# A feed-forward stage re-cut into units of 1024 columns, with its transposes moved to the DMA engines

**Profile.** The page is one execution under the profiler, slowest core; times in us unless marked ns, Lnnn a source line. Parts: engine busy times, 40 slices in busy tenths (PEclk is TensorE's granted clock), DMA queues, the critical chain, the costliest instruction groups (busy, mean ns, idle before and its releaser), DMA issues. The chain is left out here.

```text
span 714.4 us, 15849 instructions
## 1 busy us (share of the span) xinstructions
PE 671.0 (94%) x4848; PEld 377.2 (53%) x4882; DVE 590.4 (83%) x1178; ACT 458.0 (64%) x730; POOL 418.0 (59%) x427
## 2 busy tenths in 40 slices
PE   4889999999999999958999999999999999999996
PEld 3556666665666656534545454545454545454452
DVE  3478888888888888746899999999999999999983
ACT  2366665565666666652768686868686767677663
POOL 3244555444444444123777777777777777777773
PEclk9999999999999999988899999999999999999999
DMA  7234544443443433130000000000000000000000
GB/s 245 79 100 145 162 141 132 132 150 116 134 132 132 132 118 113 50 118 0 16 17 29 15 29 15 29 15 29 19 25 29 15 29 15 29 15 29 16 31 29
DMA packets 45673, 50.14 MB, mean 70 GB/s; under 512 B 3664, under 2 KB 28240, under 8 KB 45392
## 3 DMA queue, kind: packets, MB, share of 16 engines
q1 hardware_dynamic: 44832, 48.25, 21.1%
q10 hardware_dynamic: 816, 1.57, 0.6%
HBM read 41.42 MB, written 8.39 MB: 70 GB/s over the span
## 5 line engine op out<-in xcount | busy, mean ns | idle before, releaser
L326 POOL TENSOR_TENSOR h<-PT,w_in 128x512 f32<-128x512 f32 x128 | 167.1, 1316 | 51.8 <-ACT PT L483 51.6
L488 ACT ACTIVATE h<-h,quant_h 128x1024 f32<-128x1024 f32 x64 | 70.1, 1141 | 104.1 <-DVE quant_h L948 104.1
L297 POOL TENSOR_TENSOR oL<-h,oH 128x512 fp32r<-128x512 f32 x32 | 43.2, 1349 | 157.5 <-ACT oH L381 157.5
L710 PE MATMUL ST<-w_up,v_side 128*128 128x512 bf16 x511 | 132.2, 381 | 0.1
L710 PE MATMUL S<-w_up,v_side 128*128 128x512 bf16 x480 | 125.5, 381 | 5.5 <-DVE PT L923 3.5
L375 ACT ACTIVATE PT<-ST 128x1024 f32<-128x1024 f32 x64 | 65.7, 1027 | 90.8 <-PE ST L576 90.4
L727 PE MATMUL Y<-w_down,hT 128*128 128x512 bf16 x511 | 116.1, 380 | 0.2 <-ACT hT L495 0.2
L932 DVE TENSOR_REDUCE peak_c<-h 128x1 f32<-128x512 f32 x128 | 87.0, 680 | 24.4 <-POOL h L326 24.4
L332 POOL TENSOR_SCALAR w_in<-h 128x1024 bf16<-128x1024 f32 x64 | 66.6, 1047 | 54.2 <-ACT h L488 54.2
L923 DVE SCALAR_TENSOR_TENSOR PT<-S,step_x,b_up 128x512 f32<-128x512 f32 x128 | 95.5, 746 | 2.1 <-PE S L710 0.7
L926 DVE SCALAR_TENSOR_TENSOR w_in<-ST,step_x,b_up 128x512 f32<-128x512 f32 x128 | 95.1, 743 | 1.2 <-PE ST L710 0.5
(11 more groups left out here) (99 smaller groups left out, 1177.6 us busy)
## 6 DMA issues: line engine op xcount, KB each, us to landing
h<-in_x SPq DMA_DIRECT2D x32, 256.0 KB, 2.7
w_in<-in_L_ffn_gate_w SPq DMA_DIRECT2D x32, 256.0 KB, 2.9
w_in<-in_L_ffn_val_w SPq DMA_DIRECT2D x32, 256.0 KB, 3.3
w_in<-in_L_ffn_out_w SPq DMA_DIRECT2D x32, 256.0 KB, 3.7
out<-y_out SPq DMA_DIRECT2D x32, 256.0 KB, 2.0
k_side<-in_ctx SPq DMA_DIRECT2D x32, 64.0 KB, 2.4
v_side<-in_ctx SPq DMA_DIRECT2D x32, 64.0 KB, 2.8
X<-in_L_xattn_Wc ACTq DMA_DIRECT2D x1, 1024.0 KB, 6.4
```

The lines of the kernel that those rows point to most:

```text
L326: pool.tensor_tensor(h[t.half][:, c, :], gate[:, c, :], val[:, c, :], ALU.mult).then_inc(h_ready, 1)
L488: act.activation(half_h, half_h, ACT.Identity, bias=ROUND, scale=quant_h[:, t.half:t.half + 1]).then_inc(hr_ready, 1)
L710: last = pe.matmul(B[c % 2], xqT[:, t.half, k * P:(k + 1) * P], w_up[:, part, k, c * 512:(c + 1) * 512], start=(k == 0), stop=(k == KD - 1))
```

**Timings so far.**

| What | Value |
|---|---|
| Median of 3 runs | 710.76 us |
| Profiled execution, its own time | 716.2 us |
| Span of the profiled execution | 714.4 us |
| TensorE busy over the span | 671.0 us (94%) |
| VectorE busy | 590.4 us (83%) |
| ScalarE busy | 458.0 us (64%) |
| GpSimd busy | 418.0 us (59%) |
| 540 to 680 us (feed-forward): TensorE, VectorE, ScalarE, GpSimd busy | 138.69, 129.44, 101.01, 107.84 of 140 us |
| The same stretch: DMA share, granted clock | 0.06, 1.00 |
| 180 to 320 us (attention with ternary weights): TensorE, VectorE busy | 127.56, 110.76 of 140 us |

**Computes.**

```python
def bit_linear(x, w, b):
    gamma_x = clip(max(abs(x), -1), 1e-05)
    scale_x = 127.0 / gamma_x
    x_q = clip(round(x * scale_x), -128, 127) / scale_x
    gamma_w = clip(mean(abs(w)), 1e-05)
    w_q = clip(round(w / gamma_w), -1, 1) * gamma_w      # ternary weights
    return x_q @ w_q.T + b

x = x + attention(layernorm(x), ctx, ctx) @ Wc.T + bc     # x: 32 x 128 x 512
g = silu(bit_linear(layernorm(x), gate_w, gate_b))        # 512 -> 2048
v = bit_linear(layernorm(x), val_w, val_b)                # 512 -> 2048
x = x + bit_linear(g * v, out_w, out_b)                   # 2048 -> 512
```

**Change tried.** Gate and value are now computed in units of 1024 columns, four to a tile, which take turns on three pairs of PSUM banks (the third pair was the two banks of the transposes). VectorE, ScalarE and GpSimd work on 1024 columns at a time too. The transposes of the quantized input, of the hidden row and of the ternary weights leave TensorE: SyncE issues DMA transposes from SBUF to SBUF, and ScalarE's copies from PSUM to SBUF fall away. The down-projection comes one tile later and alternates between two banks. One half of the last rounding step of the hidden row goes from GpSimd to ScalarE, the application of the second layer norm goes from VectorE to GpSimd, and the loops are written out. Of the diff, the core:

```diff
-        T = ctx.enter_context(nc.psum_tensor("T", [P, 512], fp32))
-        DEN = ctx.enter_context(nc.psum_tensor("DEN", [P, 512], fp32))
+        TD = ctx.enter_context(nc.psum_tensor("TD", [P, 2, 512], fp32))
+        T, DEN = TD[:, 0, :], TD[:, 1, :]
         O = ctx.enter_context(nc.psum_tensor("O", [P, 512], fp32))
         Y = ctx.enter_context(nc.psum_tensor("Y", [P, 512], fp32))
-        turn = (T, DEN)
...
+        pairs = (S, ST, TD)
+        Y2 = (Y, O)
...
+            def turn_w(t):
+                chunk = t.n - WCHUNKS
+                sp.wait_ge(tern_ready, chunk + 1)
+                up = w_up[:, :, :, :].rearrange("p m k n -> p (m k) n")
+                sp.dma_start_transpose(up[:, :, chunk * P:(chunk + 1) * P],
+                                       tern[:, 0:2, :].rearrange("p m n -> p (m n)")).then_inc(w_turned, 16)
+                sp.dma_start_transpose(w_down[:, chunk, :].rearrange("p (r n) -> p r n", n=P), tern[:, 2, :]).then_inc(w_turned, 16)
             def second_pass(t):
                 loads(t, t.n + 2 - WCHUNKS, tern_ready, t.n + 1 - WCHUNKS)
+                turn_w(t)
...
+            def turn_x(t):
+                if t.there():
+                    sp.wait_ge(xq_ready, t.n + 1)
+                    wait(sp, up_done, (t.n - 1) * 4)
+                    sp.dma_start_transpose(xqT[:, t.half, :].rearrange("p (k n) -> p k n", n=P), xq[:, t.half, :]).then_inc(x_placed[t.half], 16)
+            def turn_h(t, part):
+                if t.there():
+                    sp.wait_ge(hq_ready[part], t.n + 1)
+                    wait(sp, down_done, t.n - 1)
+                    sp.dma_start_transpose(hT[:, t.half, part * 1024:(part + 1) * 1024].rearrange("p (k n) -> p k n", n=P),
+                                           hq[:, part * 1024:(part + 1) * 1024]).then_inc(h_placed[part], 16)
             def store(t):
-                sp.wait_ge(y_ready, t.n + 1)
...
+                if t.there():
+                    sp.wait_ge(y_ready, t.n + 1)
+                    sp.dma_start(y[t.n:t.n + 1].rearrange("t p n -> p t n"), y_out[:, t.half:t.half + 1, :]).then_inc(stored[t.half], 16)
+            def step2(t):
+                store(t.ahead(-2))
+                turn_x(t.ahead(2))
+                turn_h(t, 0)
+                turn_h(t, 1)
+            straight(0, 1, turn_x)
+            straight(-1, 0, step2)
+            sp.wait_ge(wc_done, TILES)
+            sp.dma_start(bo[:], b_out.unsqueeze(0).to_broadcast([P, D])).then_inc(bo_in, 16)
+            straight(0, 34, step2)
...
+            def ln2(t):
+                if t.there():
+                    u = t.half
+                    pool.wait_ge(rstd2_ready, t.n + 1)
+                    wait(pool, xq_ready, t.n - 1)
+                    pool.tensor_scalar(xr[:, u, :], X[:, t.n, :], minus_mean[:, t.n:t.n + 1], rstd[:, u:u + 1], ALU.add, ALU.mult).then_inc(xn2_ready, 1)
...
+            def gated(t, pair):
+                if t.there():
+                    part = slice(2 * pair, 2 * pair + 2)
+                    pool.wait_ge(silu_done, t.n * 2 + pair + 1)
+                    pool.wait_ge(up_read, t.n * 4 + pair * 2 + 2)
+                    wait(pool, hq_ready[0], t.n - 1)
+                    wait(pool, hq_ready[1], t.n - 1)
+                    if t.n == 1 and pair == 0:
+                        pool.wait_ge(wc_done, TILES)
+                    pool.tensor_tensor(h[t.half][:, part, :], gate[:, part, :], val[:, part, :], ALU.mult).then_inc(h_ready, 1)
+            def unround(t):
+                if t.there():
+                    wait(pool, h_placed[0], t.n * 16)
+                    pool.wait_ge(hr_ready, t.n * 2 + 1)
+                    half_h = h[t.half][:, 0:2, :].rearrange("p c n -> p (c n)")
+                    pool.tensor_scalar(hq[:, 0:1024], half_h, -ROUND, 1.0, ALU.add, ALU.mult).then_inc(hq_ready[0], 1)
...
+            def step2(t):
+                unround(t)
+                gated(t.ahead(1), 0)
+                gated(t.ahead(1), 1)
+                root2(t.ahead(4))
+                ln2(t.ahead(4))
+                add_bo(t.ahead(1))
...
-            def place_w_up(t):
...
-            def place_x(t):
...
+            def unround(t):
+                if t.there():
+                    wait(act, h_placed[1], t.n * 16)
+                    act.wait_ge(hr_ready, t.n * 2 + 2)
+                    half_h = h[t.half][:, 2:4, :].rearrange("p c n -> p (c n)")
+                    act.activation(hq[:, 1024:2048], half_h, ACT.Copy, bias=-ROUND).then_inc(hq_ready[1], 1)
...
+                round_x(t.ahead(2))
+                unround_x(t.ahead(2))
                 round_h(t, 0)
                 round_h(t, 1)
                 silu(t.ahead(1), 0)
-                square(t.ahead(3))
-                round_x(t.ahead(2))
+                unround(t)
+                square(t.ahead(4))
                 silu(t.ahead(1), 1)
-                unround_x(t.ahead(2))
...
+            straight(16, 30, second_pass)
...
-            def turn_w(t):
...
+            def up(t, u):
+                if t.there():
+                    pair, part = divmod(u, 2)
+                    n = t.n * 4 + u
+                    if u == 0:
+                        pe.wait_ge(x_placed[t.half], t.turn * 16 + 16)
+                    wait(pe, up_read, n - 2)
+                    for c in range(2):
+                        columns = slice(pair * 1024 + c * 512, pair * 1024 + c * 512 + 512)
                         for k in range(KD):
-                            last = pe.matmul(B[c % 2], xqT[:, t.half, k * P:(k + 1) * P], w_up[:, part, k, c * 512:(c + 1) * 512],
+                            last = pe.matmul(pairs[n % 3][:, c, :], xqT[:, t.half, k * P:(k + 1) * P], w_up[:, part, k, columns],
                                              start=(k == 0), stop=(k == KD - 1))
-                        last.then_inc(done, 1)
...
+                    last.then_inc(up_done, 1)
 
             def down(t):
-                wait(pe, y_ready, t.n)
...
+                if t.there():
+                    wait(pe, y_ready, t.n - 1)
+                    for k in range(WCHUNKS):
+                        if k % 8 == 0:
+                            pe.wait_ge(h_placed[k // 8], t.n * 16 + 16)
+                        last = pe.matmul(Y2[t.half][:], hT[:, t.half, k * P:(k + 1) * P], w_down[:, k, :], start=(k == 0), stop=(k == WCHUNKS - 1))
+                    last.then_inc(down_done, 1)
 
             def step2(t):
-                up(t.ahead(1), 0)
...
+                for u in range(4):
+                    up(t.ahead(1), u)
+                down(t.ahead(-1))
 
             straight(30, 31, lambda t: project(t, (0, 1, 2, 3)))
-            straight(32, 33, turn_w)
+            pe.wait_ge(w_turned, 32 * WCHUNKS // 2)
+            pe.wait_ge(maxed, TILES * 2)
+            straight(0, 1, lambda t: up(t, 0))
+            pe.wait_ge(exp_done, TILES * 2)
+            straight(0, 1, lambda t: up(t, 1))
+            straight(31, 32, lambda t: project(t, (0, 1, 2, 3)))
+            pe.wait_ge(w_turned, 32 * WCHUNKS)
+            pe.wait_ge(m_placed, TILES)
+            pe.wait_ge(den_turned, TILES)
+            straight(0, 1, lambda t: up(t, 2))
+            straight(0, 1, lambda t: up(t, 3))
+            pe.wait_ge(x_done, TILES)
             pe.wait_ge(o_scaled, TILES)
-            straight(0, 2, turn_x)
...
+            straight(0, 33, step2)
...
+            def add_bias(t, u):
+                if t.there():
+                    pair, part = divmod(u, 2)
+                    n = t.n * 4 + u
+                    dve.wait_ge(up_done, n + 1)
+                    wait(dve, h_ready, (t.n - 1) * 2 + pair + 1)
+                    if u == 0:
                         dve.wait_ge(step_x_ready, t.n + 1)
-                    dve.scalar_tensor_tensor(out=gate[:, c, :], in0=G[c % 2], scalar=step_x[:, t.half, 0:1],
...
+                    to = (gate, val)[part][:, 2 * pair:2 * pair + 2, :].rearrange("p c n -> p (c n)")
+                    dve.scalar_tensor_tensor(out=to, in0=pairs[n % 3][:, :, :].rearrange("p c n -> p (c n)"),
+                                             scalar=step_x[:, t.n % 4, part:part + 1], in1=b_up[:, part, pair * 1024:(pair + 1) * 1024],
+                                             op0=ALU.mult, op1=ALU.add).then_inc(up_read, 1)
+            def peak(t, pair):
+                if t.there():
+                    dve.wait_ge(h_ready, t.n * 2 + pair + 1)
+                    dve.tensor_reduce(peak_c[:, t.n % 4, pair:pair + 1], h[t.half][:, 2 * pair:2 * pair + 2, :].rearrange("p c n -> p (c n)"),
+                                      AX.X, ALU.max, apply_absolute_value=True).then_inc(peak_ready, 1)
...
             def step2(t):
+                finish(t.ahead(-2))
+                peak(t, 1)
+                h_scale(t)
                 add_bias(t.ahead(1), 0)
                 add_bias(t.ahead(1), 1)
-                ln2_variance(t.ahead(3))
+                x_peak(t.ahead(3))
```

(226 more changed lines are left out.)

200 lines of the change are left out of this document (32 added, 168 removed).

**Forecast.** The prediction took TensorE to bound the kernel in both stages and summed 710.8 - 38 (feed-forward) - 14 (attention's second half) - 7 (handover) + 3 (last tile) = 655 us, between 638 and 690 in 8 cases of 10.

**Effect.** The kernel now needs 2.0% more time.

The changed kernel takes 727.2 us (median of 4 runs, 726.73 to 728.29); the kernel before took 713.24 us beside it (710.54 to 717.91). The ratio is 1.0204, 95% interval 1.0165 to 1.0243: about 2% slower, where 655 us was forecast. The profiled spans are 725.4 and 714.4 us.

What follows compares the result with a forecast made beforehand.

Steps and rivals of the forecast that it cites:

- TensorE's floor of 10.35 us a feed-forward tile: Feed-forward: 48 matmuls of about 0.216 us each; the remaining 1.36 us of the 11.71 us tile is twenty transposes, now on DMA.
- VectorE has 9.5 to 10 us of work a tile: Feed-forward: bias steps, maxima, finish and small steps stay close to TensorE's floor, so a tile takes 10.5 us.
- 38 us saved: Feed-forward: 10.5 us a tile saves 1.2 us on each of 32 tiles, about 38 us.
- The ternary weights' transposes leave TensorE: Attention's second half: transposes and waits for ScalarE's copies, some 0.9 us on 16 tiles, about 14 us saved.
- The handover saves 7 us: Handover: TensorE waited 7.16 us for the quantized input; tile 0's input is ready earlier, saving about 7 us.
- The last tile's chain is longer, 3 us: Last tile: two DMA transposes replace TensorE's, so the chain is longer, 3 us lost.
- The way to a slower time: Feed-forward: 655 KB a tile in one transpose queue; at 14 us a tile, about 765 us; slower by over 1%: 0.09.

**Why the prediction was wrong.**

The forecast was 655 us; the kernel takes 727.2 us, 2% more than before. **The main cause is one VectorE instruction on 2 columns, which makes the two steps of the quantized input.** It takes 0.21 us when GpSimd is idle. In the changed kernel it starts just after GpSimd's product of 1024 columns has started, and it ends with it, after 2.24 us, in every steady tile. With that instruction alone split into two of one column, 0.19 and 0.20 us each, the kernel took 676.23 us, 51 us less. With GpSimd's product cut into halves instead, the wait fell to 1.15 us and the kernel took 703.75 us. DMA transposes were in flight beside the instruction in all three.

The Trainium skill describes this ("Advanced Engine Details and Errata", section "VectorE Performance Modes"): one of VectorE's SBUF ports is shared with GpSimd, "so GPSIMD instructions and 2p Vector instructions will interfere/block eachother", and its table gives the 2p mode "2x-2p", which tensor_scalar instructions like this one can run in, to source and destination in SBUF whose most major dimension other than 1 is even in both, or odd and equal. By that rule the form of 2 columns can wait and that of 1 column, which has no such dimension, can't; the runs agree, with 2.24 us against 0.19 us. They show the times, and not the port itself.

Point by point:

- *TensorE's floor of 10.35 us a feed-forward tile, 1.36 us below the old turn, all of it transposes.* Right: with the one-column steps a tile took 10.36 us and TensorE was busy 139.31 of 140 us. In the kernel as changed a tile took 12.20 us, because VectorE could not free the banks in time: TensorE's waits there were all for its bias steps.
- *VectorE has 9.5 to 10 us of work a tile, so a tile takes 10.5 us.* **This step failed.** The large terms were right (bias steps 1.19 to 1.25 us apart, forecast 1.2; GpSimd's product 2.36 us, forecast 2.6). The small steps were lumped together as if their cost were their size, and one of them had come to cost 2.24 us. So VectorE was busy 132.47 of 140 us, which is 11.5 us of each 12.20 us tile; with the step split into single columns it was 131.60 of 140 us, 9.7 us of 10.36, inside the forecast. The term was forecast as 38 us saved; the stretch from the first tile's gate and value to the last down-projection became 10.8 us longer. The old trace held the hint: the 2-column step took 354 ns at the median where the one-column step of the hidden row took 195 ns, and it ended with GpSimd's addition, at 550.67 against 550.65 us. The change doubled the length of GpSimd's product and put that instruction beside it.
- *The ternary weights' transposes leave TensorE, 14 us saved in the attention's second half.* Wrong in its premise that TensorE would go on setting the turn. Its work fell, but the turn grew from 9.48 to 10.00 us, since a ring of TensorE and VectorE, each waiting for the other's step in turn, closes there: VectorE rounded three pieces of weights ahead of the maxima that TensorE waits for. With the maxima moved ahead of the rounding and nothing else, the turn fell to 8.66 us and the kernel took 710.56 us. Why the turn got longer than before is read from the traces and wasn't separated by a run: ScalarE no longer copies transposed weights, so GpSimd's subtraction starts 0.3 us ahead of the rounding where it started 1.0 us behind it, and the rounding takes 2.08 us in place of 1.27.
- *The handover saves 7 us, since the first quantized input is ready earlier.* The premise held and the saving did not come. ScalarE had the input ready at 303.11 us, and TensorE waited for it till 319.82, 7.59 us against 7.16 before: its DMA transpose was issued only at 311.99 us. SyncE issues in order, and the transpose stood behind the last weights' transposes and two loads of 1024 KB (the biases). It took 7.3 us to land, the longest of the 32 such transposes, whose median is 2.4. Lines of the changed kernel:

```profile
302.48 0.63 ACT L478 ACTIVATE k_side<-xn 128x512 bf16<-128x512 f32 x1
...
309.56 1.28 SPq L228 DMA_TRANSPOSE w_down<-tern  x1
...
310.89 0.58 SPq L250 DMA_DIRECT2D b_up<-in_L_ffn_gate_b  x1
...
311.51 0.43 SPq L251 DMA_DIRECT2D b_up<-in_L_ffn_val_b  x1
...
311.99 4.66 SPq L258 DMA_TRANSPOSE xqT<-k_side  x2
...
319.82 3.19 PE L666 MATMUL S<-w_up,xqT 128*128 128x512 bf16 x7 [7.59 <-DMA xqT<-k_side]
```

The stretch from the last tile's value matmuls of the attention to the end of gate and value of the first tile shrank by 2.7 us all the same. Most of that is TensorE's own transposes of the first two inputs, with a short wait between them, which took 1.77 us of it before (318.62 to 320.39 us). This is read from the traces; no run moved the loads.

- *The last tile's chain is longer, 3 us.* About right: from the first rounding of the last hidden row to the end it took 12.17 us before (702.23 to 714.40) and 14.77 us after (710.63 to 725.40), 2.6 us more. Of that, 1.5 us come behind the start of the last down-projection (7.50 us before, 9.04 after).
- *The way to a slower time: an ordered queue of transposes that needs 14 us a tile.* The time did come out slower, but not by this. In the feed-forward the DMA share rose from 0.06 to 0.37, and TensorE waited for no transpose in the steady part; in the run with one-column steps the queue kept pace with 10.36 us a tile.

With the steps split and the rounding moved together the kernel took 661.53 us, so these two causes account for 66 of the 72 us between forecast and result. The 661.53 us lie near the 655 forecast, but they belong to another kernel, and not every term of the forecast came true in it: TensorE still waits 7.9 us at the handover.

**What to carry to other kernels.**

Price the smallest instructions of a full engine by their row, not by their size: one of 2 columns cost 2.24 us a turn here, and moving or widening work on GpSimd changed it without touching it. When two instructions on VectorE and GpSimd end at the same time in turn after turn, try another form of the VectorE one (one column took 0.19 us) before re-cutting the work. And work taken from the busiest engine saves time only if no ring through another engine has nearly the same length: here TensorE's turn without the transposes met a ring through VectorE, which the order of two steps opened. An input that is ready early helps only if its transfer is issued early too: here its transpose was issued 9 us after it was ready, in order behind other transfers.

**What the runs showed of the hardware.**

In these traces VectorE's 2-column multiplication in SBUF took as long as the rest of the GpSimd instruction that was in work when it started: 0.21 us beside an idle GpSimd, 0.35 us near the end of an addition, 1.15 us with a product of 512 columns, 2.24 us with one of 1024. One-column multiplications (0.19 us), maxima of 1024 columns (1.23 us) and bias steps that read PSUM (1.27 us) ran beside GpSimd at no visible cost. A DMA transpose from SBUF to SBUF landed after these medians (tiles, count, us from issue to landing), from the changed kernel's DMA issues:

```profile
hT<-w_in SPq DMA_TRANSPOSE x64, 3.1
xqT<-k_side SPq DMA_TRANSPOSE x32, 2.4
...
w_up<-tern SPq DMA_TRANSPOSE x16, 4.8
w_down<-tern SPq DMA_TRANSPOSE x16, 3.8
```

These are 256, 128, 256 and 128 KB; the weights' transposes share the queue with the loads of that stage, and the first transpose of an input, behind two loads of 1024 KB, took 7.3 us.
